# Turning quantized rows by transposing DMA in place of TensorE in a gated feed-forward kernel

**Trace summary.** How to read it: one execution, slowest core, us unless ns; L and a number is a source line. 1 busy time by engine, 2 the same in 40 slices (tenths; PEclk the granted TensorE clock), 3 DMA queues, 4 the chain that set the end, 5 groups by cost and what they waited for, 6 DMA issues and landing times.

```text
span 179.7 us, 4202 instructions
## 1 busy us (share of the span) xinstructions
PE 171.5 (95%) x1139; PEld 157.7 (88%) x1139; DVE 147.1 (82%) x343; ACT 137.0 (76%) x268; POOL 121.1 (67%) x234
## 2 busy tenths in 40 slices
PE   7988998999999999999999999999999999999883
PEld 3557887999999999999999999999999999999763
DVE  2669898979988898889987888888898998777982
ACT  2279678977777778887888788888888888888930
POOL 1665996977777877777777788777777786233440
PEclk9999999999999999999999999999999999999999
DMA  5991121123322222222223223221222211213212
GB/s 170 323 355 64 43 77 33 32 59 88 91 88 88 88 88 67 71 67 63 83 88 88 88 88 88 78 67 62 85 68 81 60 58 58 64 58 114 64 34 88
DMA packets 14990, 15.78 MB, mean 88 GB/s; under 512 B 1665, under 2 KB 13826, under 8 KB 14978
## 3 DMA queue, kind: packets, MB, share of 16 engines
q1 hardware_dynamic: 14978, 15.64, 28.0%
HBM read 11.44 MB, written 4.19 MB: 87 GB/s over the span
## 4 chain that ended last, share of the span: by engine, by line
PE 73%; DVE 8%; ACT 6%; DMA 4%; POOL 3%; issue 3%; SPq 1%; DVEq 0%; POOLq 0%
PE ps_x L476 36%; PE ps_out L520 20%; PE ps_h L458 13%; DMA w_raw<-w 4%; PE ps_turn_g L485 2%; DVE gq L749 2%; DVE w_lo L776 1%; DVE g L668 1%; POOL normw_squared L399 1%; ACT gg L642 1%; POOL powers L421 1%; PE ps_turn_h L466 1%; ACT r L626 1%; ACT rr L629 1%; ACT iqT L587 1%
## 5 line engine op out<-in xcount | busy, mean ns | idle before, releaser
L476 PE MATMUL ps_x<-w_hi,xqT 128*128 128x352 f32 x256 | 83.3, 328 | 0.3 <-DVE g L668 0.2
L476 PE MATMUL ps_x<-w_lo,xqT 128*128 128x352 f32 x256 | 82.1, 322 | 0.0
L476 PEld LDWEIGHTS ps_x<-w_hi,xqT 128*128 128x128 f32 x256 | 48.1, 188 | 1.3 <-issue 0.5
L476 PEld LDWEIGHTS ps_x<-w_lo,xqT 128*128 128x128 f32 x256 | 48.1, 188 | 0.1
L520 PE MATMUL ps_out<-w_hi,iqT 128*128 128x256 f32 x180 | 46.3, 294 | 0.5 <-DVE y L767 0.3
L668 DVE SCALAR_TENSOR_TENSOR g<-ps_x,squares,rr 128x704 f32<-128x704 f32 x31 | 29.5, 950 | 17.9 <-ACT rr L629 17.9
L520 PE MATMUL ps_out<-w_lo,iqT 128*128 128x256 f32 x150 | 36.7, 280 | 0.0
L458 PE MATMUL ps_h<-w2c_sb,zT 128*128 128x256 f32 x128 | 34.2, 391 | 0.7 <-DVE squares L720 0.6
L749 DVE SCALAR_TENSOR_TENSOR gq<-g,powers,normw_rows 128x512 int8<-128x512 f32 x64 | 33.2, 560 | 1.7 <-POOL powers L421 1.6
L520 PEld LDWEIGHTS ps_out<-w_hi,iqT 128*128 128x128 f32 x180 | 33.9, 188 | 0.8 <-issue 0.4
L421 POOL TENSOR_TENSOR powers<-squares,exponents 128x3 f32<-128x3 f32 x32 | 27.8, 870 | 9.7 <-DVE squares L681 7.0
(11 more groups left out here) (78 smaller groups left out, 187.4 us busy)
## 6 DMA issues: line engine op xcount, KB each, us to landing
x_res<-x SPq DMA_DIRECT2D x32, 128.0 KB, 2.1
out<-y SPq DMA_DIRECT2D x32, 128.0 KB, 1.7
xT<-x_turned SPq DMA_DIRECT2D x31, 128.0 KB, 2.2
w_raw<-w SPq DMA_DIRECT2D x4, 352.0 KB, 6.6
w_raw<-w SPq DMA_DIRECT2D x2, 384.0 KB, 6.7
normw_rows<-norm_w SPq DMA_DIRECT2D x1, 352.0 KB, 6.3
head_sb<-head SPq DMA_DIRECT2D x1, 321.0 KB, 2.9
w2c_sb<-w_cond SPq DMA_DIRECT2D x1, 256.0 KB, 2.7
```

Source lines behind the costliest of these rows:

```text
L476: last = pe.matmul(ps[:, bank, 0:HB], xqT[:, t.j, k, :], w[:, part, bank, k, :], start=(n == 0), stop=(n == len(parts) - 1))
```

**Old kernel.**

- time, median of 3 runs: 181.31 us (181.0 to 181.72)
- time of the profiled execution: 181.55 us
- span of its profile: 179.7 us
- PE busy: 171.5 us (95%)
- DVE busy: 147.1 us (82%)
- ACT busy: 137.0 us (76%)
- POOL busy: 121.1 us (67%)
- granted TensorE clock: 1.00 (the 2.4 GHz level) throughout
- largest lines: L476 (up) 83.3 and 82.1 us, L520 (down) 46.3 and 36.7 us

**Reference program.**

```python
# _cond_ref: x is (128, 32, 256), q is (128, 128)
q_emb = relu(q @ W3 + b3)
x1 = (n * x + x.sum(axis=1, keepdims=True)) * q_emb[:, None, :]
h = relu(x1 @ W2 + b2)
# _ffn_ref: hidden is 704
xq = quant_input(h)                    # rounded to 8 bits by the row's maximum
a, b = split(xq @ w13.T, 2)
gated = square(relu(a)) * b
inner = gated * rsqrt(mean(gated * gated) + eps) * norm_w
out = x + quant_input(inner) @ w2.T
```

**Patch.** Both kinds of turn go to the DMA queue: SyncE issues a transposing transfer of the conditioned row for tiles 6 to 31 and of the gated row for tiles 2 to 29, from SBUF to SBUF, into two new double buffers. The first tiles, and for the gated row the last two, are still turned by TensorE. ScalarE copies from these buffers. In steps 6 to 30 ScalarE copies the turned gated row and then rounds the conditioned row ahead of the second power. GpSimd's scaling waits for the second of three parts of the gated row's rounding where it waited for the third. The hardware loop begins at step 6.

```diff
+        turned = sb("turned", [P, 2, TURNS, P], I16)
+        turned_hidden = sb("turned_hidden", [P, 2, P], I16)
...
-        LOOP_FROM, LOOP_TO = 4, TILES - 2 - SUM_AHEAD
+        LOOP_FROM, LOOP_TO = 6, TILES - 2 - SUM_AHEAD
+        DMA_FROM, DMA_TO = 2, TILES - 2
+        HIDDEN_DMA_FROM = LOOP_FROM
...
# sync, step, behind the store of y and ahead of the load of x_res
+                t = s.ahead(ROUND_AHEAD)
+                if t.live and hidden_by_dma(t):
+                    done(sp, hq_ready, t)
+                    sp.sem_inc(turn_asked, 1)
+                    sp.dma_start_transpose(turned_hidden[:, t.j, :], hq[:, t.j, :].bitcast(I16)).then_inc(turned_hidden_ready[t.j], 16)
+                t = s.ahead(-1)
+                if t.live and by_dma(t):
+                    done(sp, gq_ready, t)
+                    sp.sem_inc(turn_asked, 1)
+                    sp.dma_start_transpose(turned[:, t.j, :, :], gq[:, t.j, :].bitcast(I16)).then_inc(turned_ready[t.j], 16)
...
# gpsimd, scale_x
-                    done(pool, gq_ready, t.ahead(-SCALE_AHEAD - 1))
+                    done(pool, gq_mostly_ready, t.ahead(-SCALE_AHEAD - 1))
...
# tensor, step
-                    turn_hidden(s.ahead(TURN_AHEAD))
-                if s.ahead(-TURN_BEHIND).live and not s.first_is(TILES + 1):
+                    if not hidden_by_dma(s.ahead(TURN_AHEAD)):
+                        turn_hidden(s.ahead(TURN_AHEAD))
+                if s.ahead(-TURN_BEHIND).live and not s.first_is(TILES + 1) and not by_dma(s.ahead(-TURN_BEHIND)):
                     turn_gated(s.ahead(-TURN_BEHIND))
...
# scalar
             def leave_turn(t):
-                done(act, turn_g_ready, t)
+                wait_turned(act, t)
+                done(act, out_ready, t.ahead(-2))
+                pairs = turned[:, t.j, :, :].rearrange("p k n -> p (k n)") if by_dma(t) else turn_g
...
# scalar, step, behind leave_turn_hidden
-                if s.ahead(ROUND_AHEAD).live and not s.first_is(0):
+                if s.first_is(1):
                     hidden_normed(s.ahead(ROUND_AHEAD))
+                full = not s.before(LOOP_FROM) and s.live
+                if full:
+                    leave_turn(s.ahead(-TURN_BEHIND))
+                    if s.ahead(ROUND_AHEAD).live:
+                        hidden_normed(s.ahead(ROUND_AHEAD))
...
# behind the second power
-                if s.ahead(-TURN_BEHIND).live:
+                if s.ahead(ROUND_AHEAD).live and not s.before(2) and not full:
+                    hidden_normed(s.ahead(ROUND_AHEAD))
+                if s.ahead(-TURN_BEHIND).live and not full:
                     leave_turn(s.ahead(-TURN_BEHIND))
...
# vector, gate_round, and its second part
-                if t.before(DOWN_BEHIND + 1):
-                    done(dve, turn_g_ready, t.ahead(-2))
+                if not t.before(2):
+                    wait_turned(dve, t.ahead(-2))
+                part.then_inc(gq_mostly_ready, 1)
```

More of the change, by code:

```diff
@@ L42 @@
 I8 = mybir.dt.int8
+I16 = mybir.dt.int16
 ALU = mybir.AluOpType
@@ L211, in adaln_ffn_kernel @@
         inv2_ready = sem("inv2_ready")
+        gq_mostly_ready = sem("gq_mostly_ready")
         gq_ready = sem("gq_ready")
         turn_g_ready = sem("turn_g_ready")
+        turned_ready = [sem(f"turned_ready{j}") for j in range(2)]
+        turned_hidden_ready = [sem(f"turned_hidden_ready{j}") for j in range(2)]
+        turn_asked = sem("turn_asked")
         iqT_ready = sem("iqT_ready")
@@ L290, in is_last, with by_dma, turns_before, wait_turned @@
             return t.first_is(TILES - 1)
+        def by_dma(t):
+            return not isinstance(t.i, int) or DMA_FROM <= t.index < DMA_TO
+        def turns_before(t):
+            return t.index + 1 if t.index < DMA_TO else t.index + 1 - (DMA_TO - DMA_FROM)
+        def wait_turned(engine, t):
+            if by_dma(t):
+                engine.wait_ge(turned_ready[t.j], (t.i * (UNROLL // 2) + (t.c // 2 + 1) - DMA_FROM // 2) * 16)
+            else:
+                engine.wait_ge(turn_g_ready, turns_before(t))
+        def hidden_by_dma(t):
+            return not isinstance(t.i, int) or t.index >= HIDDEN_DMA_FROM
+        def wait_turned_hidden(engine, t):
+            if hidden_by_dma(t):
+                engine.wait_ge(turned_hidden_ready[t.j], (t.i * (UNROLL // 2) + (t.c // 2 + 1) - HIDDEN_DMA_FROM // 2) * 16)
+            else:
+                done(engine, turn_h_ready, t)
         def slot(t):
@@ L577, in hidden_normed @@
                 scale_known(act, t)
-                done(act, turn_h_ready, t.ahead(-2))
+                if not t.before(2):
+                    wait_turned_hidden(act, t.ahead(-2))
                 act.activation(hq[:, t.j, :], hb[:, t.j, :], ACT.Relu, scale=scale_of(t)).then_inc(hq_ready, 1)
             def leave_turn_hidden(t):
-                done(act, turn_h_ready, t)
-                act.activation(xqT[:, t.j, :, :], turn_h.bitcast(I8).rearrange("p (n k) -> p k n", k=KD), ACT.Copy).then_inc(xqT_ready, 1)
+                wait_turned_hidden(act, t)
+                done(act, x3_ready, t.ahead(-2))
+                pairs = turned_hidden[:, t.j, :] if hidden_by_dma(t) else turn_h
+                act.activation(xqT[:, t.j, :, :], pairs.bitcast(I8).rearrange("p (n k) -> p k n", k=KD), ACT.Copy).then_inc(xqT_ready, 1)
             def leave_turn(t):
-                done(act, turn_g_ready, t)
+                wait_turned(act, t)
+                done(act, out_ready, t.ahead(-2))
+                pairs = turned[:, t.j, :, :].rearrange("p k n -> p (k n)") if by_dma(t) else turn_g
                 act.activation(iqT[:, t.j, :, :].rearrange("p (k b) n -> p k b n", b=2),
-                               turn_g.bitcast(I8).rearrange("p (k n b) -> p k b n", k=TURNS, b=2), ACT.Copy).then_inc(iqT_ready, 1)
+                               pairs.bitcast(I8).rearrange("p (k n b) -> p k b n", k=TURNS, b=2), ACT.Copy).then_inc(iqT_ready, 1)
             def last_step(t):
```

**Outcome.** New time over old: 1.0242, so slower.

The changed kernel takes 185.67 us (median of 4 runs, 184.81 to 186.0), the kernel before on the same chip 181.16 us: ratio 1.0242, 95% interval 1.0193 to 1.0291. It is slower by 2.4%; the forecast was 176.6 us. The profile is of the slowest execution (186.0 us, mean granted clock 0.989); the one execution that kept a clock of 1.00 took 184.81 us, still 3.1 us above the slowest one of the kernel before.

What follows compares the result with a forecast made beforehand. The prediction took TensorE to set the pace between fill and drain. From 181.3 us it took off 5.1 us for transposes, giving 176.2 us, and added 0.4 us for late turns: 176.6 us, range 175.0 to 185.0 us.

Steps and rivals of the forecast that it cites:

- TensorE sets the pace, and without the turns a tile costs it 0.19 us less.: On TensorE, between fill and drain: four transposes leave each tile, 0.19 us, about 5.1 us in all.
- A transposing transfer lands about as soon as a plain one, 2.2 us.: On the DMA queue: both turned rows together are 128 KB, and a plain transfer of that size lands 2.2 us after issue.
- With some tenths for the two issues, one behind the other on SyncE, it fits into 3.0 us.: Between gated row ready and its copy on ScalarE: 3.2 us of room, about 3.0 us at the shorter pace, suffices.
- 0.4 us are added for turns that land late.: On the DMA round trip: an allowance of 0.4 us for late turns, raising 176.2 us to 176.6 us.
- The copy of the turned gated row falls into the 0.82 us in which ScalarE waited for the steps, the scale of its rounding.: On ScalarE: the 0.80 us copy fills idle time before the conditioned row's rounding, so the square behind is hardly later.
- It would be slower if every turn took twice as long to land, about 193 us.: Slower case on DMA: landing some 4.5 us, ScalarE idle about 1.4 us a tile, pace about 5.5 us; slower given 0.26.
- The fill, the last tile and the arithmetic stay as they are.: Outside the steady tiles and on the other engines: no change in time was expected.

**Why the prediction was wrong.**

The main cause: the change has two halves that cost no time by themselves, and together they close a loop of one tile. SyncE issues the turn of the conditioned row (the hidden turn) and behind it the turn of the gated row; ScalarE copies the turned gated row and only then rounds the next conditioned row, for which SyncE's next issue waits. One round takes 5.01 us by the trace (0.60 from the rounding's start to the first issue, 1.33 to the second, 2.33 to the copy, 0.75 to the next rounding). So the pace, the time from one tile to the next, stays at 5.02 us, where it had been 4.97 us and about 4.8 us was forecast, although TensorE has less to do. With ScalarE's old order (the copy behind the second power) and all turns by DMA the kernel took 179.45 us (ratio to the kernel before 0.9886), with the new order (the copy, then the rounding, ahead of the second power) and all turns on TensorE 181.23 us (0.9977), with both 185.67 us (1.0242). With the new order and only the gated turns by DMA, so that SyncE has one such issue in a tile, it took 178.19 us (0.9775), at a pace of 4.85 us.

The loop took the gain away; most of what makes the kernel slower than before are turns that landed late, for which the loop leaves no room. In three places a round or a landing was 0.86, 0.50 and 1.81 us longer than usual (rounds of 5.87 and 5.51 us in place of 5.01, a landing of 4.14 us in place of 2.33): together about 3.2 us, an estimate, of the 5.07 us lost from tile 6 to tile 31. The changed kernel does not make such a loss up: after its tile of 5.88 us the next four take 5.01, 5.27, 4.73 and 5.08 us. With the hidden turns on TensorE the tile behind a late turn took 5.65 us, and the next five 4.69 us on the mean, below that kernel's pace.

The start-up differs from profile to profile (tile 0 is gated at 14.3 to 16.7 us). Without it, from the gating of tile 6 to that of tile 31, the profiles give 122.5 us before, 127.6 us with the change, 121.7 us with ScalarE's old order, 122.6 us with all turns on TensorE, and 119.4 us with only the hidden turns on TensorE: the same picture.

Point by point:

- *TensorE sets the pace, and without the turns a tile costs it 0.19 us less.* Right in part: with the three gated turns gone and the hidden one kept, the pace was 4.85 us against 4.97 us, and TensorE was busy for all of the time from 60 to 140 us. With all four gone, in ScalarE's old order, it was 4.90 us: 0.07 us of the 0.19 us were gained, and what took the rest is open.
- *A transposing transfer lands about as soon as a plain one, 2.2 us.* Right for the median, 2.3 us for both kinds of turn; the longest took 3.5 us (hidden) and 4.1 us (gated). The Trainium skill, Advanced Engine Details and Errata, section X-Bar Transpose (TRN2), says that transposing DMAs are as fast as regular ones; the landing in this trace agrees. The issue does not: SyncE is busy 1.13 us with the hidden and 1.20 us with the gated turn, and 0.33 to 0.43 us with a plain transfer in the same stretch.
- *With some tenths for the two issues, one behind the other on SyncE, it fits into 3.0 us.* This is the step that failed. The second issue starts 1.33 us after the first, so that the turn of a gated row ready at 99.00 us was issued at 100.38 us and copied at 102.71 us: 3.7 us in place of the 3.0 us of room. ScalarE waited 0.84 us for it. With the order of the two issues exchanged, the hidden row was the late one, and the time rose to 189.88 us.
- *0.4 us are added for turns that land late.* This term was mis-sized: about 3.2 us, by the estimate above, since the loop has no slack in which a late turn could pass.
- *The copy of the turned gated row falls into the 0.82 us in which ScalarE waited for the steps, the scale of its rounding.* True with the turns on TensorE (181.23 us, no loss), but the prediction took the rest of the schedule as fixed. It weighed one wait against one slack and did not follow what the copy holds up: the rounding, and through it the next issue. With the rounding put ahead of the copy the kernel took 186.06 us: there the copy stood in a second loop, through ScalarE's second power and the floor from it, VectorE's peak, GpSimd's powers and steps and back to the rounding, and the pace was 5.15 us.
- *It would be slower if every turn took twice as long to land, about 193 us.* The kernel was slower without that condition. In the steady part the landing was not the cause: it took 2.3 us, and ScalarE stood still for 0.84 us of a tile, where 1.4 us were named.
- *The fill, the last tile and the arithmetic stay as they are.* The last tiles did not. Of the 5.07 us, 1.35 came between tiles 6 and 8, where both turns of one tile landed late, 1.0 in the next 18 tiles, 0.6 in the next four, and 2.1 at tile 31, where one turn landed after 4.14 us and TensorE stood still for 3.09 us.

Why these turns were late is not settled. The share of the DMA queues between the issue of the last one and its landing, from 165.6 to 169.8 us (packets, MB, share of 16 engines), holds one packet of an instruction queue:

```profile
q1 hardware_dynamic: 787, 0.37, 34.2%
q8 instruction: 1, 0.02, 1.9%
```

Another such packet lies between 144.1 and 146 us, where the issue of a hidden turn took 1.73 us and its landing 2.9 us, and another between 49.0 and 49.5 us, where both turns of a tile were late; the only other one of this queue came at 30 us, ahead of the first turn by DMA. From 139.1 to 141 us there is none, and both turns there landed after 2.3 us. Packets of a second instruction queue (q14) passed too, one between 59 and 63 us, and the turns there landed after 2.3 us. So the late turns and the q8 packets coincide; that a load of code delays a turn was not tried. The kernel before has such packets too, five of them, but its waits from 40 to 175 us show none for a transfer.

**What to carry to other kernels.**

Before moving a step to another queue, write down the whole round from an operation to the same operation of the next tile, with the issuing engine as a station of its own: two issues in line are a term of the sum. If the round comes near the pace, a late landing is paid in full, and no later tile makes it up. When a change has two parts that meet in one chain, time each part without the other: here each alone cost nothing or gained, and only both together lost.

**What was not expected of the hardware.**

Issuing a transposing transfer from SBUF to SBUF held SyncE for 1.13 us where it moved 32 KB and for 1.20 us where it moved 96 KB, about three times the 0.33 to 0.43 us of plain transfers of 128 KB, while the median landing was nearly the same, 2.3 us against 2.2 us. (The sizes are those of the rows, 128 x 256 and 128 x 768 8-bit numbers.) So here the extra cost of such a transfer lay on the engine that asks for it, and differed little between the two sizes.

The granted clock of TensorE fell at the end, after TensorE had stood still for 3.09 us. The busy times of the engines in three stretches, and behind them the granted clock:

```profile
165.00:170.00 5.00, 4.19 (x28) 3.85 (x27) 3.49 (x7) 2.33 (x6) 1.83 (x4) 1.00 0.32 82
170.00:175.00 5.00, 1.91 (x11) 1.88 (x11) 3.22 (x8) 4.78 (x11) 1.75 (x4) 0.85 0.54 146
175.00:180.00 5.00, 4.53 (x32) 4.08 (x31) 4.12 (x12) 2.04 (x5) 2.10 (x5) 0.81 0.10 33
```

By single microseconds it stood at 1.00 up to 173 us, at 0.50, the level of 1.2 GHz, from 174 to 176 us, and at 1.00 again from 177 us. It cost little here: the gating of the last tile was already 4.26 us late when it began, and from there to the end of the span it took 11.28 us, against 11.04 us before and 11.26 us in the kernel with all turns on TensorE, whose clock stayed at 1.00.
